# Residual of the first sequence from its first buffer, and three gate results in other banks, in a sandwich block of attention and experts

**Profiler page.** How to read it: one execution, slowest core, us unless ns; L and a number is a source line. 1 busy time by engine, 2 the same in 40 slices (tenths; PEclk the granted TensorE clock), 3 DMA queues, 4 the chain that set the end, 5 groups by cost and what they waited for, 6 DMA issues and landing times.

```text
span 272.6 us, 6117 instructions
## 1 busy us (share of the span) xinstructions
PE 243.6 (89%) x2315; PEld 163.8 (60%) x2334; DVE 181.6 (67%) x478; ACT 133.5 (49%) x217; POOL 125.7 (46%) x141
## 2 busy tenths in 40 slices
PE   5999789398889999999899999999899979999980
PEld 2466657265547757565577566665666646788860
DVE  6278971959887746996987559978847473353323
ACT  2366716252881568419845494178511842342211
POOL 4242701100833495353374873533547534777522
PEclk9999999869999999999999999999999999999996
DMA  7921674202583322343447514432456004707301
GB/s 161 208 58 27 151 152 110 32 11 63 193 252 87 105 93 51 84 132 93 107 140 227 164 32 102 128 89 70 152 188 202 1 10 152 212 24 252 94 0 40
DMA packets 40127, 30.30 MB, mean 111 GB/s; under 512 B 17786, under 2 KB 31138, under 8 KB 40098
## 3 DMA queue, kind: packets, MB, share of 16 engines
q1 hardware_dynamic: 39522, 29.58, 39.8%
q0 software_dynamic: 144, 0.26, 0.6%
q10 hardware_dynamic: 432, 0.07, 0.2%
HBM read 22.98 MB, written 1.31 MB: 89 GB/s over the span
## 4 chain that ended last, share of the span: by engine, by line
PE 42%; DVE 21%; ACT 12%; issue 8%; POOL 7%; SPq 5%; DMA 3%; POOLq 0%; ACTq 0%; DVEq 0%
PE y_ps L1235 7%; SPq L315 4%; PE y_ps L1034 4%; PE gate_ps L1193 3%; DMA heads_out<-in_L_attn_x 3%; DVE pair_sb L907 3%; PE gate_ps L1195 3%; PE gate_ps L1194 3%; DVE row_max L823 3%; PE score_ps L1212 3%; ACT pair_sb L658 2%; ACT L658 2%; PE y_ps L1212 2%; ACT x L557 2%; ACT probs L624 2%
## 5 line engine op out<-in xcount | busy, mean ns | idle before, releaser
L473 POOL TENSOR_TENSOR pair_sb<-pair_sb,route_wide 128x512 f32<-128x512 f32 x64 | 81.8, 1284 | 76.4 <-DMA route_wide<-route_dram 31.3
L658 ACT ACTIVATE pair_sb<-gate_ps 128x512 f32<-128x512 f32 x64 | 38.2, 597 | 72.8 <-PE gate_ps L1195 72.1
L1235 PE MATMUL y_ps<-pair_sb,down_t 128*128 128x512 f32 x96 | 50.7, 609 | 0.0
L1193 PE MATMUL gate_ps<-x_hi,gu_hi 128*128 128x512 f32 x64 | 41.3, 646 | 4.2 <-ACT pair_sb L658 4.2
L907 DVE TENSOR_TENSOR pair_sb<-pair_sb,up_even 128x512 f32<-128x512 f32 x32 | 21.9, 684 | 31.2 <-ACT pair_sb L658 23.1
L907 DVE TENSOR_TENSOR pair_sb<-pair_sb,up_odd 128x512 f32<-128x512 f32 x32 | 21.8, 680 | 17.6 <-PE up_odd L1195 8.2
L1194 PE MATMUL gate_ps<-x_hi,gu_lo 128*128 128x512 f32 x64 | 25.5, 398 | 0.0
L1195 PE MATMUL gate_ps<-x_lo,gu_hi 128*128 128x512 f32 x64 | 25.5, 398 | 0.0
L1193 PEld LDWEIGHTS gate_ps<-x_hi,gu_hi 128*128 128x128 f32 x64 | 12.3, 192 | 18.3 <-issue 9.5
L834 DVE STREAM_TRANSPOSE probs_t<-probs 128x1024 f32<-128x1024 f32 x16 | 19.1, 1224 | 0.4 <-ACT probs L624 0.4
L823 DVE TENSOR_REDUCE row_max<-score_ps 128x8 f32<-128x512 f32 x28 | 17.9, 679 | 0.7 <-PE score_ps L1091 0.7
(11 more groups left out here) (220 smaller groups left out, 463.5 us busy)
## 6 DMA issues: line engine op xcount, KB each, us to landing
route_wide<-route_dram SPq DMA_DIRECT2D x128, 128.0 KB, 3.0
qk_parts<-qk_split SPq DMA_DIRECT2D x36, 68.0 KB, 2.0
carry_kept<-carry_kept SPq DMA_DIRECT2D x4, 514.0 KB, 4.7
heads_out<-in_L_attn_x SPq DMA_DIRECT2D x5, 256.0 KB, 3.9
pair_sb<-in_L_ffn_gate_up_proj SPq DMA_DIRECT2D x4, 256.0 KB, 5.1
route_wide<-in_L_ffn_gate_up_proj SPq DMA_DIRECT2D x4, 256.0 KB, 4.6
v_own<-v_rows SPq DMA_DIRECT2D x48, 18.0 KB, 1.9
x_sb<-in_L_attn_x SPq DMA_DIRECT2D x3, 256.0 KB, 3.4
```

The lines of the kernel that those rows point to most:

```text
L473: pool.tensor_tensor(hidden[:, p % HB, :], gated[:, n % GB, :], route_wide[:, n % RING, :], ALU.mult).then_inc(hidden_ready, 1)
L658: act.activation(silu_sb[:, p % 2, :], gate_ps[:], ACT.Silu).then_inc(silu_ready, 1)
L1193: pe.matmul(ps, w_hi, a_hi, start=start, stop=False)
L1235: pe.matmul(y_ps[:], down_t[:, p, :], hidden[:, p % HB, :], start=(p == 0), stop=(p == PAIRS - 1)).then_inc(down_done, 1)
```

**Timings so far.**

- median of three runs (lowest to highest): 273.26 us (272.66 to 274.73)
- profiled execution: time, span: 274.4 us, 272.6 us
- TensorE busy: 243.6 us (89% of the span)
- VectorE, ScalarE, GpSimd busy: 181.6, 133.5, 125.7 us
- chain that ended last, by engine: PE 42%, DVE 21%, ACT 12%, issue 8%, POOL 7%, SP queue 5%, DMA 3%
- granted TensorE clock, mean over the span: 0.98
- granted TensorE clock, 44 to 54 us: 0.95
- granted TensorE clock, 54 to 60 us: 0.51
- granted TensorE clock, 60 to 79 and 79 to 82 us: 1.00
- TensorE busy in 44 to 54 us: 5.53 of 10.00 us

**Computes.**

```python
# per sequence: x is 512 x 128
x = x + layernorm(attention(layernorm(x)))
h = layernorm(x)
scores = softmax(h @ classifier.T)
topk_idx = top_k(scores + bias, 6)
w_full = scatter(2.5 * scores at topk_idx)      # 512 x 40
out = h * w_full[:, 32:].sum(-1)
for e in range(32):
    gate, up = split(h @ Wgu[e].T)
    out = out + w_full[:, e] * (silu(gate) * up @ Wd[e].T)
x = x + layernorm(out)
```

**Modification.** The first sequence's addition of the residual reads `x_sb`, where the first load put x, and the second load is issued for sequences 1 to 3 only; the load of sequence 2 into `x_sb` waits until that addition's statistics are done. In all units but the last, the gate of pair 5 goes into `work_a` and that of pair 7 into the first bank of `score_ps`; the waits of pairs 5 to 8 follow from that. The clock-keeping matmuls ahead of pair 7 (five in the first step, three in the second and third) go away, and their wait for the shifted scores moves to the gate of pair 7. The first mixing of values into `work_a` waits for the silu of pair 5, and the transposing of heads for that of pair 7.

```diff
@@ -270,6 +270,12 @@
 
             return (late, slot + PAIRS) if slot < 0 else (early, slot)
 
+        def gate_bank(e, p):
+
+            if e == LAST:
+                return gate_ps[:]
+            return {5: work_a[:], 7: score_ps[:, 0]}.get(p, gate_ps[:])
+
         def value_banks(a):
 
             return ((gate_ps[:], up_even[:]), (work_a[:], work_b[:]))[a] if a < 2 else (score_ps[:, 0], score_ps[:, 1])
@@ -304,6 +310,8 @@
             def load_x(a):
                 if a != 1:
                     at_least(sp, xn_ready, TILES * a)
+                if a == 2:
+                    sp.wait_ge(x1_var_ready, 1)
                 sp.dma_start((x_second if a == 1 else x_sb)[:], x[bass.ds(a, 1)].rearrange("a (j p) h -> p (a j) h", p=P)).then_inc(x_in, 16)
 
             def part_queries_keys(a):
@@ -394,7 +402,7 @@
                     value_slots = SP_AT["values_second" if late is None else "values"]
                     if a is not None and slot in value_slots:
                         spread_values(a, value_slots.index(slot))
-                    if b is not None and slot == SP_AT["x_again"]:
+                    if b is not None and not first(b) and slot == SP_AT["x_again"]:
                         load_x_again(b)
                     if a is not None and a + 1 < NSEQ and slot == SP_AT["x"]:
                         load_x(a + 1)
@@ -655,7 +663,7 @@
                 n = e * PAIRS + p
                 act.wait_ge(gate_done, n + 1)
                 at_least(act, gated_ready, n - 1)
-                act.activation(silu_sb[:, p % 2, :], gate_ps[:], ACT.Silu).then_inc(silu_ready, 1)
+                act.activation(silu_sb[:, p % 2, :], gate_bank(e, p), ACT.Silu).then_inc(silu_ready, 1)
 
             def take_y(e, a):
                 if e == LAST:
@@ -849,11 +857,11 @@
 
             def add_attention(b):
                 dve.wait_ge(attn_rstd_ready, b + 1)
-                dve.wait_ge(x_again_in, 16 * (b + 1))
+                at_least(dve, x_again_in, 16 * b)
                 at_least(dve, kept_in, 16 * b)
                 for j in range(TILES):
                     last = dve.scalar_tensor_tensor(out=x1[:, j, :], in0=score_ps[:, 1, P * j:P * (j + 1)],
-                                                    scalar=a_rstd[:, j:j + 1], in1=x_again[:, j, :],
+                                                    scalar=a_rstd[:, j:j + 1], in1=(x_sb if first(b) else x_again)[:, j, :],
                                                     op0=ALU.mult, op1=ALU.add)
                 ordered(last)
                 dve.wait_ge(excess_ready, b + 1)
@@ -1155,6 +1163,7 @@
             def turn_heads(b):
                 pe.wait_ge(heads_ready, 2 * (b + 1))
                 pe.wait_ge(shifted_ready, 2 * NSTAGE * (b + 1))
+                at_least(pe, silu_ready, (b - 1) * PAIRS + 8)
                 turn_tiles(score_ps[:, 0, :], heads_out).then_inc(heads_turned, 1)
 
             def project_heads(b):
@@ -1199,8 +1208,12 @@
                 if p == 0:
                     pe.wait_ge(x2_hi_ready, e + 1)
                     pe.wait_ge(x2_lo_ready, e + 1)
-                at_least(pe, silu_ready, n)
-                three_products(gate_ps[:], gu_hi[:, p, 0, :], gu_lo[:, p, 0, :], x2_hi[:], x2_lo[:],
+                if e < LAST and p in (5, 7):
+                    if p == 7:
+                        pe.wait_ge(shifted_ready, 2 * NSTAGE * (e + 2))
+                else:
+                    at_least(pe, silu_ready, n - 1 if e < LAST and p in (6, 8) else n)
+                three_products(gate_bank(e, p), gu_hi[:, p, 0, :], gu_lo[:, p, 0, :], x2_hi[:], x2_lo[:],
                                True, True).then_inc(gate_done, 1)
                 at_least(pe, gated_ready, n - 1)
                 three_products(up_ps[p % 2][:], gu_hi[:, p, 1, :], gu_lo[:, p, 1, :], x2_hi[:], x2_lo[:],
@@ -1285,9 +1298,6 @@
                     for phase in range(3):
                         at = slot, phase
                         e, p = pair_of(slot, late, early)
-                        if a is not None and at == (7, 0):
-                            pe.wait_ge(shifted_ready, 2 * NSTAGE * (a + 1))
-                            keep_clock(score_ps[:, 0], 5 if late is None else 3)
                         if e is not None and phase == 1:
                             gate_and_up(e, p)
                         if late is None and b is not None and at == (0, 1):
@@ -1326,6 +1336,7 @@
                                 if at == PE_AT["scores"][u]:
                                     scores(a, u)
                             if at == PE_AT["mix_first"]:
+                                pe.wait_ge(silu_ready, (a - 1) * PAIRS + 6)
                                 mix_values(a, 0)
                         if late is not None and at == PE_AT["turn_y"]:
                             turn_y(late)
```

**Effect.** Faster: a run takes 3.6% less time than it did.

The changed kernel takes 263.84 us (median of four runs, 263.19 to 264.71); the kernel before took 273.72 us in the same comparison (median of four, 272.66 to 274.73). The ratio is 0.9641, with a 95% interval of 0.9589 to 0.9694, so about 9.9 us are gone.

A forecast was written before the change was run, and what follows sets the result against it. It took the kernel as bound by the first residual's repeated transfer and by TensorE waiting for ScalarE at pair 7; 5.2 us (4.3 + 0.9) plus 1.8, nothing and 0.4 made 7.4 off 273.3, so 266.0 us, between 263.5 and 269.5.

The forecast's parts named there:

- The main cause: First sequence's residual: reading it from the first load's buffer, instead of fetching it again, was to save 5.2 us.
- the second cause: Gate of pair 7, waiting for the silu of pair 6: a bank of its own, 1.8 plus 0.4 us.
- The load's wait: First sequence's residual addition: starts about 4.8 us sooner, but clock-keeping products hold back the transposes, so 4.3 us.
- The load's clock term: Transposes and logits after TensorE's 4.31 us wait: full instead of half clock, about 0.9 us more.
- The gate in the first unit: Pair 7's gate starts near 79.5 us; mixing and downs move up by some 2 us: 1.8 us.
- The gates in the second and third unit: Residual's transfer waits behind stores that TensorE does not drive: nothing in the second unit, 0.4 us in the third.
- The way to the other side: Gaps at pair 7 without clock-keeping products: clock falls in all three units, some 3 us each, ending near 278 us.

The follow-up runs named there:

- the gate part: Kernel before with gates of pairs 5 and 7 in other banks, clock-keeping products ahead of pair 7 gone, first sequence's second load kept: 269.61 us, ratio 0.9845.

**Why the prediction was right in its causes and too small in its sum.**

**The main cause.** The repeated load of the first sequence's x bounded the first step. With the first residual read from the first buffer and all gates left in one bank, the kernel took 267.38 us against 273.6 us: 6.2 us, where 5.2 were predicted. The bank of its own for the gate of pair 7 is the second cause: the gate part brought 4.0 us alone (269.61 us) and 3.5 us on top of the load part (267.38 to 263.84 us), where 2.2 were predicted. Together that is the 9.9 us measured, where 7.4 us were predicted (7.4 off 273.3 is 265.9 us; the forecast has 266.0). Both parts were priced too low, and the causes were the ones named. (A unit below is one sequence of 512 tokens.)

**The load's wait: the mechanism as forecast, 4.5 us instead of 4.3.** The prediction let the addition start when the reciprocal deviation is there, and held the transposes behind it back until the 4.05 us of clock-keeping products are done. Both are seen: the addition starts 0.03 us after the deviation ends (40.72 + 1.02 and 41.77 us), 4.7 us sooner after the heads than before where 4.8 were said, and the transposes start as the last product runs out (43.97 + 4.05 = 48.02 and 47.86 us; ends of matmuls are modelled). From the first transposes of heads to these it was 15.75 us before, and it is 11.27 us now and in each of the four other kernels without the second load.

**The load's clock term was too small: 1.5 us instead of 0.9.** The prediction said that transposes and logits would run at the full clock once TensorE no longer waits. From the start of these transposes to that of the routing weights it is 6.92 us now and was 8.39 us. The transposes take 0.60 instead of 1.12 us and the eight logits products 1.08 instead of 1.77 us; the three clock-keeping products that stand between them shrink too, from 1.49 to 0.81 us. On the way from the transposes to VectorE's first read of the logits, 0.52 us come back at the transposes and 0.56 us from the first logits product on, 1.1 us in all and near the 0.9; another 0.38 us come back between the two, where these three products delay the logits, and them the estimate did not name. The granted clock of this work is 1.00 after and 0.51 before; the two levels are 2.4 and 1.2 GHz, and before it fell TensorE had been idle for 4.31 us. The Trainium skill, on the page TensorE: Matmul & The Clock Gate, section "Wait — 56ns, not 53.3ns?", gives 426.7 ns from start to start for 512 columns at the low level and 215.7 ns at the high one. The traces agree at the low level (0.43 us from one gate product to the next) and show 0.23 to 0.24 us at the high one. The interval is 8.39 and 8.38 us in the traces of the two kernels with the gap (before, and gates alone), and 6.91 or 6.92 us in those of the five without it. With 36 instead of 19 products in the gap the kernel before took 1.6 us less (272.04 us, ratio 0.9942, interval 0.9905 to 0.9979), and the granted clock over the span was 0.986 to 0.995 in the eight executions near that time, against 0.966 to 0.977 before, which fits; no trace of such an execution is on record, so the term rests on the intervals.

**The gate in the first unit: right, 1.6 us where 1.8 were said.** The prediction let the gate of pair 7 start right behind the down product ahead of it, and what follows move up. From the first routing weights to the second residual it is 32.2 to 32.8 us in the four kernels with a bank for pair 7, and 34.05 and 34.08 us before and with the load alone. The gate of pair 7 starts 0.46 us after the down product ahead of it, before 3.13 us. Putting the clock-keeping products back in front of it left 264.4 us, and taking them away with the gates in one bank took 269.21 us, so it is the bank and not the missing products that pays.

**The gates in the second and third unit: this step failed.** The prediction gave nothing and 0.4 us, because the residual's second load waits behind stores at the end of the tail, which TensorE does not drive; 0.7 and 1.0 us came through, and the 0.7 are not clear of the spread. The first half of the reasoning holds to a few hundredths: in all seven kernels the tail's first addition comes 39.2 to 39.3 us after the residual's, and the store 6.96 to 6.98 us after that. What failed is that the load was taken to follow the store at a fixed distance. From the store to the load it is 4.41 to 5.15 us in three kernels with all gates in one bank (before, the load part alone, and the load part without the clock-keeping products) and 3.78 to 4.31 us in the four with a bank for pair 7, 0.8 us less in the mean, while the time from the load's issue to the addition is the same in the mean (4.3 and 4.2 us). The queue's rows in the second unit, first before and then after the change (store, four issues of route rows, load):
```profile
142.28 0.39 SPq L351 DMA_DIRECT2D out<-tail_sb  x1
...
143.32 3.61 SPq L341 DMA_DIRECT2D route_wide<-route_dram  x4
146.97 0.59 SPq L346 DMA_DIRECT2D heads_out<-in_L_attn_x  x1
```
```profile
133.68 0.39 SPq L359 DMA_DIRECT2D out<-tail_sb  x1
...
134.72 2.70 SPq L349 DMA_DIRECT2D route_wide<-route_dram  x4
137.46 0.59 SPq L354 DMA_DIRECT2D heads_out<-in_L_attn_x  x1
```
The four issues took 3.42 to 4.06 us before and with the load alone, and 2.69 to 2.72 us in all that have a bank for pair 7. One issue of the four makes the difference: it took 1.69 us in the second unit before and 2.11 us in the third, and at most 0.78 us in the changed kernel, where the others take some 0.6 us in both. Why it is longer is not settled. With one bank and no products the four took 2.72 us in the second unit and 3.55 us in the third, so the bank itself is not shown to be the reason. In that second unit nothing was gained all the same: the load then waited 0.6 us for TensorE's transposes of heads. In the third unit before, the two paths ended together, the load landing at about 206.95 us and the addition starting at 207.05 us, released by GpSimd; now the addition waits 1.71 us for the load.

**Pair 5: right that it gives nothing.** The prediction put no time on it. With its gate back in the common bank the kernel took 264.0 us against 263.84 us. (The change puts six gate results into other banks, those of pairs 5 and 7 in three units, and not three as the title has it; three of them count.)

**The way to the other side was real but not taken.** The prediction feared that without the clock-keeping products the gaps at pair 7 let the clock fall in all three units at 3 us each. Without them, and with the gates in one bank, this happened in the first unit alone, after 2.19 us of idle time: granted clock 0.55 to 0.60 for some 4 us, and a stage 1.5 us longer than in the kernel that keeps them (35.59 and 34.08 us), half the price that was feared. The whole kernel took 269.21 us against 267.38 us, with executions that overlap. The prediction's 278 us do not add up either: three times 3 us on top of 273.3 is 282 us with no gain at all. In the other two units TensorE was idle for 1.76 us and the clock stayed at 1.00. In the changed kernel the gate itself fills the gap, and the clock is 1.00 there in all three units.

**What kept the silu of pair 6 late.** A table load of 1.28 us stands ahead of it in every trace (ScalarE changes from exponentials to silus there), and it ends at the same distance behind the exponentials with and without the change. The Trainium skill, on the page ScalarE: Activation LUTs, section "What ACT_TABLE_LOAD costs", has 1,283 ns for the load, which these rows show, and 1,380 ns more for a drain, which they do not: in the kernel with the load part alone the load starts at 72.82 us, 0.02 us after the exponentials end, and the silu follows at 74.11 us. The bank takes TensorE out of this wait; the wait itself is still there for VectorE, whose product of pair 6 waits 0.99 us for this silu now and waited 1.00 us before.

**What to carry to other kernels.**

Before a buffer is filled a second time, see whether the first copy is still there: here the repeated load cost not its 3.7 us but 6.2 us, with the queue ahead of it and the clock that fell while TensorE waited. Where one result bank makes a matmul wait for another engine's read, a bank that is idle at that moment lets real work take the place of clock-keeping products; removing the products without giving TensorE that work gained nothing, and in one unit of three the clock fell. A limit on another queue bounds a gain, but read which parts of its interval keep their length before you set the gain to zero: here 46.3 us of some 55 stood still, and the 4 to 5 us between store and load did not.

**What was not expected of the hardware.**

The opening, which is the same in all these kernels up to the first transposes of heads, took between 35.60 and 38.81 us. A part of it is the first 25 clock-keeping products, which took 6.95 to 8.48 us. A difference of 1.2 us between the profiled spans of before and after (11.0 us against 9.9 us of the medians) lies there; the program is the same up to that point, so it is not counted as the change's.

Four issues of route rows on the same queue took 2.7 us in some kernels and up to 4.06 us in others, at the same place in the program, with one issue of up to 2.11 us among others of some 0.6 us; no run here tells why.
